# A graph network's last gather pass as a dense product over a transposed byte matrix

### What does this kernel compute?

```python
def _L1_gnn_ref(x, edge_index, Ws, bs, ln_w, ln_b):
    src, dst = (edge_index[0], edge_index[1])
    deg = jnp.zeros((n,), x.dtype).at[dst].add(1.0) + 1.0
    dinv = jax.lax.rsqrt(deg)
    enorm = (dinv[src] * dinv[dst])[:, None]
    self_norm = (dinv * dinv)[:, None]
    h = x
    for l in range(Ws.shape[0]):
        hw = h @ Ws[l]
        agg = jnp.zeros_like(hw).at[dst].add(enorm * hw[src])
        agg = agg + self_norm * hw + bs[l]
        ...                                   # normalized over all nodes and features
        h = jax.nn.relu(hn)
    return h

def _L2_gnn_ref(mu, x, edge_index, edge_w, W1, W2, W3, W4):
    h_x = relu(x @ W1.T)
    h_e = relu(edge_w[:, None] @ W2.T)
    h_mu = relu(mu @ W3.T)
    cat_feat = jnp.concatenate([h_x[dst], h_e, h_mu[dst]], axis=1)
    agg = jax.ops.segment_sum(cat_feat, src, num_segments=n_nodes)
    agg = relu(agg @ W4.T)
    return relu(h_x + h_mu + agg)

...
h = jnp.maximum(_layernorm(x, axis=-1), 0.0)
x = x + _L1_gnn_ref(h, edge_index, L1_gnn_Ws, ...)
h = jnp.maximum(_layernorm(x, axis=-1), 0.0)
x = x + _L2_gnn_ref(h, node_vec1, edge_index, edge_weight, L2_gnn_W1, ...)
h = jnp.maximum(_layernorm(x, axis=-1), 0.0)
x = x + _L3_gnn_ref(h, edge_index, edge_attr_32, ...)
```

### What does the change do?

A second byte matrix `adjt`, the transposed one (row: destination, column: source), is zeroed beside the first, and GpSimd scatters it in three parts, in layers one, two and three of the dense stage. The last stage runs over it as the dense layers do, seven groups of 105 tiles, with the network of the fourth layer and the finishing of the group before written between the rounds. `dense` becomes a loop over 21 rounds of five tiles; VectorE copies each tile's three stationary terms (192 columns) into one of five fixed slots (`STAT`). The own term is put on the diagonal of `adj`, as a byte (one DMA of 12,544 single ones; the count of a scattered pair on the diagonal is raised by one), and `own` is gone; so that the byte holds, a full run is 240 instead of 256. A group's accumulators are cleared by four products with zeros (`cleared`).

```diff
-FULL = 256
+FULL = 240
 NV = 7
 NR = 5
+NT = 65
...
+    adjt = dram("adjt", (AB * P, NP), U8)
...
             def adj_zero(row):
-                act.dma_start(adj[bass.ds(row, P), :].rearrange("p (a e) -> p a e", a=2), zero_half).then_inc(sem("adj_zero"), 16)
+                for t in (adj, adjt):
+                    act.dma_start(t[bass.ds(row, P), :].rearrange("p (a e) -> p a e", a=2), zero_half).then_inc(sem("adj_zero"), 16)
...
+            act.wait_ge(sem("adj_zero"), ZEROS)
+            act.dma_start(bass.AP(tensor=adj.tensor, offset=0, ap=[[NP + 1, P], [P * (NP + 1), NJ]]), one8[:, :],
+                          allow_slow_non_contiguous=True).then_inc(sem("diagonal"), 16)
...
             pool.wait_ge(sem("adj_full"), 16 * TILES)
...
+            for l in range(LAYERS):
+                for s in range(3):
+                    pool.wait_ge(sem(f"layer_table{s}"), (l + 1) * (16 * PER_SLOT[s]))
+                    pool.sem_inc(sem("turns"), 1)
+                virtual_rows(srow)
+                if l:
+                    adj_out(adjt_cells, CELLT, VALT, "adjt_full", (l - 1) * TILES // (LAYERS - 1), l * TILES // (LAYERS - 1))
+
+            pool.wait_ge(sem("adjt_full"), 16 * TILES)
             for x in range(2):
                 pool.wait_ge(sem(f"e_out{x}"), 8 * NCH)
             for g in range(NG):
...
-            gather_pass("fwd", N4 - NCH, 16 * NIT, 32, TP + 16)
-            runs_done(3)
-            pool.wait_ge(*dve_at("he_ready"))
-            ends(AG, runs64, endrow[1], 2 * NG)
+            pool.wait_ge(sem("table_out"), TP + 16)
+            pool.wait_ge(sem("terms"), UE + NG2)
+            virtual_rows(drow)
...
+            def tile(u, r, i, base, stop=False):
+
+                pe.wait_ge(sem("conv_d"), u * (DN_ROUND * NK) + (r * DN_ROUND + DN_ROUND + DPOS[i]))
+                if i in BY_ACT:
+                    pe.sem_inc(sem("turns"), 1)
+                    pe.wait_ge(sem("conv_a"), u * (NA * NK) + (r * NA + NA + i // 2 + 1))
                 for t in range(3):
                     for c, w in SPLIT:
                         for h in range(2):
-                            m = pe.matmul(PS[h * D:(h + 1) * D, base + c:base + c + w], stat(t), rhs[:, h * QW + c:h * QW + c + w],
-                                          start=start and t == 0, stop=False, skip_group_check=True)
-                return m
+                            m = pe.matmul(PS[h * D:(h + 1) * D, base + c:base + c + w], STAT[i][:, t * D:(t + 1) * D],
+                                          RING[i][:, h * QW + c:h * QW + c + w], start=False, stop=stop and t == 2, skip_group_check=True)
+                m.then_inc(sem("ring_free"), 1)
...
+            def dense(u, x):
 
                 base = 2 * x * 512
                 pe.wait_ge(sem("group_used"), u + 1)
...
+                pe.sem_inc(sem("turns"), 1)
+                cleared(u, base)
+                with pe.Fori(0, NK) as r:
+                    for i in range(NR):
+                        tile(u, r, i, base)
...
+            pe.wait_ge(sem("terms"), UE + NG2)
+            for g in range(NG2):
+                def beside(r):
+                    if r == 2 and g:
+                        turned(g - 1)
+                    for m in range(2):
+                        for i in range(3):
+                            if r == MLP_AT[m] + 2 * i:
+                                mlp(g * 2 + m, i)
+                dense_beside(UE + g, g % 2, beside)
+            turned(NG2 - 1)
...
+            def to_bf16(u, r, stat, off):
+
+                for i in range(NR):
+                    dve.wait_ge(sem("ring_free"), u * AB + (r * NR + (i + 1)))
                     dve.sem_inc(sem("turns"), 1)
-                    dve.wait_ge(sem("ring_free"), u * AB + (r * NR + (i + 1)))
-                    dve.tensor_copy(RING[i], RAW[i]).then_inc(sem("conv_d"), 1)
+                    dve.tensor_copy(STAT[i], stat[:, bass.ds(r * (NR * 3 * D) + (i - off) * 3 * D, 3 * D)]).then_inc(sem("conv_d"), 1)
+                    if i in BY_DVE:
+                        dve.wait_ge(sem(f"ring_in{i}"), u * (16 * NK) + (r * 16 + 16))
+                        dve.sem_inc(sem("turns"), 1)
+                        dve.tensor_copy(RING[i], RAW[i]).then_inc(sem("conv_d"), 1)
...
+            for g in range(NG2):
+                for r in range(NK):
+                    to_bf16(UE + g, r, *((STAT_T, 0) if r < NT // NR else (STAT_R, NT)))
+                    if g and r < 5:
+                        finish(g - 1, r)
+                    if g == 0 and r == NK // 2:
+                        virtual_terms(LAYERS)
+                    for m in range(2):
+                        if 0 <= r - MLP_AT[m] + 3 < 3:
+                            gather3(g * 2 + m, r - MLP_AT[m] + 3)
+                        if r == MLP_AT[m] + 4:
+                            store3(g * 2 + m)
+            for k in range(5):
+                finish(NG2 - 1, k)
```

More of the change, by code:

```diff
@@ L188, in gnn_kernel @@
         CS = sb("CS", [1, P + 1])
-        srow = sb("srow", [P, NV], I32)
-        srow_f = sb("srow_f", [P, NV])
+        srow, drow = (sb(n, [P, NV], I32) for n in ("srow", "drow"))
+        row_f = sb("row_f", [P, NV])
         vrow = sb("vrow", [P, NV])
@@ L324, in gnn_kernel @@
         assert NP - n_nodes < QW - 512
-        adj_cells = adj.rearrange("r (c o) -> (r c) o", o=1)
+        ZEROS = 16 * 2 * AB
+        adj_cells, adjt_cells = (t.rearrange("r (c o) -> (r c) o", o=1) for t in (adj, adjt))
         table_n = table.rearrange("(j p) d -> p j d", p=P)
@@ L592, in _, with out_rows @@
             table_out(1)
[L593 to L602, removed]
+            def out_rows(g):
+                sp.wait_ge(sem("x_ready"), g + 1)
+                sp.dma_start(out[:, g * GW2:(g + 1) * GW2], X[:, g * GW2:(g + 1) * GW2]).then_inc(sem("out"), 16)
+            sp.wait_ge(sem("adjt_full"), 16 * TILES)
+            sp.wait_ge(sem("terms"), UE + NG2)
+            sp.wait_ge(sem("table_out"), TP + 16)
+            for g in range(NG2):
+                with sp.Fori(0, NK) as r:
+                    for i in range(NR):
+                        adj_in(UE + g, g, r, i, adjt)
+                if g:
+                    out_rows(g - 1)
+            out_rows(NG2 - 1)
             sp.wait_ge(sem("out"), 16 * NG2)
@@ L687, in _, with adj_out, virtual_rows @@
             ends(T, runs_l064, endrow[0], 0)
-            def adj_out(t0, t1):
+            def adj_out(cells, idx, val, full, t0, t1):
                 for t in range(t0, t1):
                     pool.indirect_dma_start(
-                        adj_cells, bass.IndirectOffsetOnAxis(ap=CELL[:, t:t + 1], axis=0),
-                        VAL[:, t:t + 1], None, bounds_check=CELLS - 1, oob_is_err=False).then_inc(sem("adj_full"), 16)
-            pool.wait_ge(sem("adj_zero"), 16 * AB)
+                        cells, bass.IndirectOffsetOnAxis(ap=idx[:, t:t + 1], axis=0),
+                        val[:, t:t + 1], None, bounds_check=CELLS - 1, oob_is_err=False).then_inc(sem(full), 16)
+            pool.wait_ge(sem("adj_zero"), ZEROS)
+            pool.wait_ge(sem("diagonal"), 16)
             pool.wait_ge(*dve_at("cells_ready"))
-            adj_out(0, TILES // 4)
+            adj_out(adj_cells, CELL, VAL, "adj_full", 0, TILES // 4)
+            pool.wait_ge(*dve_at("cells_t_ready"))
             runs_done(2)
             ends(AG, runs64, endrow[1], NG)
-            adj_out(TILES // 4, TILES)
+            adj_out(adj_cells, CELL, VAL, "adj_full", TILES // 4, TILES)
             pool.wait_ge(sem("adj_full"), 16 * TILES)
+            def virtual_rows(rows):
+                for k in range(NV):
+                    pool.indirect_dma_start(VT[:, k * D:(k + 1) * D], None, table,
+                                            bass.IndirectOffsetOnAxis(ap=rows[:, k:k + 1], axis=0)).then_inc(sem("vt_in"), 16)
+            for l in range(LAYERS):
[6 more added lines that the diff above has]
+            pool.wait_ge(sem("adjt_full"), 16 * TILES)
             for x in range(2):
@@ L819, in project_pairs @@
                 products(NG2 - 1)
[L821 to L837, removed]
             pe.wait_ge(*dve_at("consts"))
@@ L1067, in dense, with cleared @@
+                m.then_inc(sem("ring_free"), 1)
+            def cleared(u, base):
+                pe.wait_ge(sem("conv_a"), u * (NA * NK) + (NA + 1))
+                for c, w in SPLIT:
+                    for h in range(2):
+                        pe.matmul(PS[h * D:(h + 1) * D, base + c:base + c + w], NONE, RING[0][:, h * QW + c:h * QW + c + w],
+                                  start=True, stop=False, skip_group_check=True)
+            def dense(u, x):
                 base = 2 * x * 512
@@ L1068, in dense @@
                 pe.wait_ge(sem("group_used"), u + 1)
[L1069 to L1080, removed]
@@ L1093, in _, with dense_beside @@
+                cleared(u, base)
+                with pe.Fori(0, NK) as r:
+                    for i in range(NR):
```

(180 more changed lines are left out.)

208 lines of the change are left out of this document (85 added, 123 removed).

### What did one profiled run look like?

The page is one execution under the profiler, slowest core; times in us unless marked ns, Lnnn a source line. Parts: engine busy times, 40 slices in busy tenths (PEclk is TensorE's granted clock), DMA queues, the critical chain, the costliest instruction groups (busy, mean ns, idle before and its releaser), DMA issues. The chain is left out here.

```text
span 16303.5 us, 225841 instructions
## 1 busy us (share of the span) xinstructions
PE 7765.3 (48%) x60690; PEld 5600.3 (34%) x60690; DVE 5819.6 (36%) x10211; ACT 5120.4 (31%) x8214; POOL 7531.8 (46%) x7181
## 2 busy tenths in 40 slices
PE   3333332565555510520001556999999993321111
PEld 2222222555555510420000444656565663211110
DVE  5555553444444420321100552443444433211112
ACT  1111111333333310310000225888888881000000
POOL 6887776555555557157776002000000003666665
PEclk6555555666666655655555668999999995555555
DMA  4444442222222271830001555666666661222222
GB/s 138 138 141 142 142 142 89 64 65 65 64 64 64 65 50 29 202 91 0 15 20 25 139 141 143 205 191 205 191 206 190 206 205 39 53 56 56 55 54 50
DMA packets 2566524, 1712.19 MB, mean 105 GB/s; under 512 B 1443526, under 2 KB 2379052, under 8 KB 2566020
## 3 DMA queue, kind: packets, MB, share of 16 engines
q1 hardware_dynamic: 2183220, 1216.73, 29.2%
q0 software_dynamic: 229568, 212.09, 5.8%
q10 hardware_dynamic: 153360, 277.67, 4.6%
HBM read 1148.08 MB, written 557.48 MB: 105 GB/s over the span
## 5 line engine op out<-in xcount | busy, mean ns | idle before, releaser
L626 POOL DMA_INDIRECT G<-node_table,IDX x3328 | 3606.9, 1084 | 2529.4 <-DMA IDX<-dst_by_src 1339.3
L656 POOL DMA_INDIRECT records<-RT,IDX x1664 | 1689.9, 1016 | 1343.8 <-ACT RT L1286 842.0
L1061 PE MATMUL PS<-AG,T 128*64 128x512 bf16 (+1 forms) x17696 | 2051.1, 353 | 33.3 <-DVE RT L1972 27.6
L692 POOL DMA_INDIRECT adj<-OH,EA x1664 | 1724.4, 1036 | 669.8 <-issue 575.8
L1411 ACT CAST AG<-AG 128x1792 bf16<-128x1792 uint8 x1176 | 1969.8, 1683 | 191.6 <-DMA AG<-adj 85.3
L1952 DVE CAST AG<-AG 128x1792 bf16<-128x1792 uint8 x1176 | 1285.9, 1094 | 1995.1 <-PE PS L1061 1639.0
L1597 DVE TENSOR_TENSOR_SCAN S<-M,S,PS 128x512 f32<-128x512 bf16 x414 | 528.3, 1276 | 2110.8 <-remote 1190.0
L721 POOL DMA_INDIRECT AG<-node_table,srow x28 | 33.6, 1199 | 2672.8 <-issue 2672.8
L1061 PEld LDWEIGHTS PS<-AG,T 128*64 128x64 bf16 x17696 | 1003.6, 110 | 706.7 <-issue 31.7
L1061 PE MATMUL PS<-AG,RT 128*64 128x512 bf16 (+1 forms) x8848 | 1210.4, 353 | 1.1 <-issue 1.1
L1150 ACT COPY R<-PS 128x512 f32<-128x512 f32 x416 | 242.1, 586 | 2932.8 <-remote 1367.8
(11 more groups left out here) (332 smaller groups left out, 13951.5 us busy)
## 6 DMA issues: line engine op xcount, KB each, us to landing
AG<-adj SPq DMA_DIRECT2D x2940, 224.0 KB
adj<-Z ACTq DMA_DIRECT2D x105, 1568.0 KB
G<-records SPq DMA_DIRECT2D x624, 128.0 KB
M<-same_dst SPq DMA_DIRECT2D x416, 128.0 KB
fill_rows<-Z ACTq DMA_DIRECT2D x104, 512.0 KB
G<-node_table,IDX POOLq DMA_INDIRECT x3328
runs_l<-R SPq DMA_DIRECT2D x208, 256.0 KB
G<-fill_rows SPq DMA_DIRECT2D x208, 256.0 KB
```

The lines of the kernel that those rows point to most:

```text
L626: pool.indirect_dma_start(G[:, i, q * D:(q + 1) * D], None, table, bass.IndirectOffsetOnAxis(ap=IDX[:, i, q:q + 1], axis=0)).then_inc(sem( ...
L656: pool.indirect_dma_start(rec, bass.IndirectOffsetOnAxis(ap=IDX[:, i, q:q + 1], axis=0), RT[:, i, q, :], None).then_inc(sem(f"scattered{i} ...
L692: pool.indirect_dma_start(adj_cells, bass.IndirectOffsetOnAxis(ap=CELL[:, t:t + 1], axis=0), VAL[:, t:t + 1], None, bounds_check=CELLS - 1 ...
L1061: m = pe.matmul(PS[h * D:(h + 1) * D, base + c:base + c + w], stat(t), rhs[:, h * QW + c:h * QW + c + w], start=start and t == 0, stop=Fal ...
```

### How fast was the old version?

| | before |
|---|---|
| median of 3 runs | 16,331.44 us (16,291.79 to 16,332.93) |
| profiled execution | 16,305.28 us, span 16,303.5 us |
| busy: PE, DVE, ACT, POOL | 7,765.3, 5,819.6, 5,120.4, 7,531.8 us |
| DMA | 1,712.19 MB, mean 105 GB/s |
| step one, 200 to 2,500 us: GpSimd's gathers | busy 1,840.5 us, idle 457.1 us on its own issue |
| a dense layer, 10,200 to 10,700 us | granted clock 1.00, DMA share 0.70, 205 GB/s |
| last stage, 13,900 to 14,300 us | granted clock 0.54, DMA share 0.26, 53 GB/s |

### What was predicted before the run?

The last stage was taken as a gather pass bound mostly by GpSimd's issue of indirect transfers. Its 1,700 us saving less 250 us given back made 1,450 us, so 14,880 us, with 14,600 to 15,220 us for eight in ten.

### What happened to the run time?

Run time went up by 3.6%.

The changed kernel takes 16,895.26 us (median of 8 runs, 16,875.24 to 16,939.95) against 16,327.99 us before: a ratio of 1.0355 with a 95% interval of 1.0337 to 1.0374. It is 3.5% slower.

The account below looks back on a forecast made before the run.

Parts of the forecast that it names:

- The last stage: Last stage: the 2,671 us gather pass becomes a fifth dense pass of about 970 us, losing 1,700 us.
- The new round: The 28 old dense groups: waiting for stationary copies on VectorE and running a loop costs 3 us a group, 85 us.
- Step one and the cells: Step one, bound by GpSimd's issue: 169 MB more zeros cost 80 us; second set of cells on VectorE, 45 us.
- The scatters: Layers one to three: 555 scatters take 770 us, fitting a layer of about 880 us; 40 us for lateness.
- The way to the other side: Dense rounds: loop, register arithmetic and in-order VectorE make 735 rounds 8.2 us, adding 1,840 us, ending near 16,630 us; slower 0.03.

### Why was the prediction wrong?

It forecast 14,880 us, 1,450 us faster; the kernel became 567 us slower, 16,895.26 us, a ratio of 1.0355 (1.0337 to 1.0374). **The main cause: GpSimd's 1,664 scatters into the second matrix, which the change puts beside layers one to three, hold TensorE's instructions up while they run.** The three layers went from 2,666.1 to 4,995.5 us, 2,329 us more. With the scatters left out they took 2,784.8 us and the whole kernel 14,743.27 us, where the kernel before took 16,429.51 us on the same chip. That is a gain of 1,686 us; the prediction's terms other than the one for the scatters add up to a gain of 1,490 us.

- **The last stage: right.** The gather pass of 2,671 us was to become a dense pass of 970 us, 1,700 us less. Measured from the end of the last layer to the end of the span, 2,839.6 us became 1,114.2 us: 1,725 us less. A group was put at 120.35 us and 10 us for what is done beside it; they came 130.0 us apart. (The old pass was read as mostly GpSimd's issue; in its chain of waits 44% is "issue" and some 32% SyncE's DMA queue. The sum does not use that reading.)
- **The new round: too dear.** 3 us a group were allowed for stationary copies on VectorE and the loop, 85 us in all. Where no scatter runs, groups follow each other after 119.55 us, 0.8 us less than before. The copies take 0.21 us each and hide behind TensorE.
- **Step one and the cells (the scatters' indices): about right, but off the path.** Twice the zeros were to cost 80 us; their last issue moved from 2,617 to 2,685 us. With the second set of cells the first scatter started 94 us later (6,038 to 6,132 us). At the end of layer zero 7.9 us of that were left.
- **The scatters: the step that failed.** They were priced as GpSimd's time, 1.39 us each and 770 us a layer, which fits beside a layer of some 880 us, with 40 us for coming late. That time was right: 554 took some 750 us, 1.36 us each. But nothing was put down, and no reason given, for what TensorE loses beside them. It lost nearly all of that time: layers one to three became 738, 726 and 865 us longer, the third with 98 gathers behind the scatters as well. The term of 40 us was 2,329 us, 2,211 us of it by the run without scatters, the rest those gathers.
- **The way to the other side was the wrong one.** The prediction named a round of five tiles paced by loop, register arithmetic and VectorE, 8.2 instead of 5.7 us, and 16,630 us. The end lay on that side, but with TensorE's rounds written out instead of looped the kernel still took 16,933.81 us.

What holds TensorE up is narrower than "a scatter" and wider than "a byte". With 64 bytes an element to rows of their own the kernel still took 16,982.12 us. With the scatters left out, 98 gathers from device memory into SBUF, issued one behind the other, still left TensorE 76 matmuls in 135 us. So neither size, target nor direction is needed. With a wait for landing after every eight scatters, the kernel took 15,551.07 us, and the layers 1,178 us each instead of 1,665. From a loop with shorter breaks it took 16,052.06 us. Both keep the whole computation, and both are faster than before.

What is shared between the two engines stays open. Back to back is not the whole condition: in step one of the kernel before, 1,509 gathers came from a loop without a pause, 1.52 us each, and TensorE ran 4,536 matmuls in those 2,300 us, against 290 in 740 us under the scatters. Whether it matters that the scatters are written out and not looped was not separated from the breaks. TensorE's pace does not follow the transfers one by one either: it is 1.40 us an instruction while they come every 1.25, 1.29 or 1.40 us, and the profile names no releaser.

It is not the loading of TensorE's code. In 710 us of rounds written out, without scatters (11,720 to 12,430 us), the instruction queue q8 carried 64 packets; under the scatters (10,900 to 11,600 us) it carried 2 in 700 us of rounds written out and none in 700 us of looped ones, and layers one to three took 5,008.2 and 4,995.5 us. The Trainium skill, in "Runtime: NRT & Kernel Launch", section "Instruction fetch mechanics", says that each engine loads its code in blocks by a DMA queue of its own and that a taken branch out of the loaded window stalls it. By that, rounds in a loop and rounds written out should behave differently if loading were slow; the traces show no such difference.

The kernel before had shown it. From 7,200 to 8,900 us it issued 1,220 of its own byte scatters, and beside them a loop of transposes, copies and products advanced a step every 58.8 us (timeline of ScalarE there):

```profile
7235.81 0.91 ACT L1157 COPY G<-PS 128x896 f32<-128x896 f32 x1 [58.59 <-remote]
7294.61 0.91 ACT L1157 COPY G<-PS 128x896 f32<-128x896 f32 x1 [57.89 <-remote]
```

Much the same loop, later and without scatters, took 5.8 us a step (chain of waits, its products on TensorE):

```profile
13544.73 3.25 PE PS L764 x14
13550.54 3.25 PE PS L764 x14
```

A step has 21 matmuls and 21 weight loads, and 58.8 us over 42 is again 1.40 us.

The slow one was set down to "issue" on TensorE (waits, 7,200 to 8,900 us):

```profile
PEld PS L764 <- issue: 599.0, 11, 55.2
```

A prediction that moves work beside another stage should look at what already ran beside that work. A stage with 1,220 scatters, a DMA share of 0.04 (7,100 to 7,500 us) and a loop at a tenth of its pace was there to be read.

### What carries over to other kernels?

An engine's idle time is no proof that work put there is free: price a long written-out run of GpSimd's indirect transfers by what TensorE does meanwhile, in a stage of the trace where the two already meet. If such transfers must run beside matmuls, break the run: waiting for each eight to land gave back 1,462 us of the 2,329 us here (4,995.5 to 3,533.7 us in three layers), though GpSimd itself got slower (1.76 instead of 1.36 us a transfer). The dense form of the last pass was a good trade by itself, 1,725 us, and its price lay in building its matrix.

### What did the runs show of the hardware?

- While GpSimd issued written-out indirect transfers back to back, TensorE got one matmul or weight load in 1.40 us (the median of 287 each in 740 us). The loop's few semaphore operations came 0.1 us behind another record.
- TensorE's bursts ran at full pace even there: in the kernel before, 14 matmuls ran in 3.25 us in the middle of such a stretch, behind 54.8 us without one. That they waited in its queue meanwhile is a reading, not shown.
- The slow pace outlasts the run: the last scatter of layer one began at 11,603.83 us, and TensorE's matmuls still came 1.4 to 4.2 us apart until 11,627 us.
- Whether other engines are held up too isn't shown. Beside the byte scatters of the kernel before, VectorE ran six operations of 0.62 us each, some 0.7 us apart, but TensorE's own bursts there were as dense.
- Indirect transfers from loops did not hold TensorE to that pace in the kernel before: the scatters of edge records in runs of eight with breaks (3,000 to 5,500 us, 1,378 of them) ran beside 9,656 matmuls, and the gathers of step one without breaks (200 to 2,500 us, 1,509 of them) beside 4,536.
